# Splitting the first expert's weights inside the self-attention steps instead of in the routing search

## The chip, the cores and the metric

The kernel runs on one core of a Trainium2 chip (trn2). The metric is the device time of one launch in microseconds, in the median of several runs.

## What is computed

One layer of a perceiver-like network on x (16 sequences of 64 tokens, 256 features, 1,024 tokens in all), in three blocks, each added to x:

- cross-attention of x (after a layer norm) to a context of 16 x 256 rows, 8 heads, with layer norms around it and a GELU output projection
- causal self-attention, 16 heads of 16
- a feed-forward block with 8 experts of width 1,024, where each expert chooses its 256 tokens:

```python
S = jax.nn.sigmoid(xt @ Wg).T
G, I = jax.lax.top_k(S, k)
ex = xt[I]
hid = jax.nn.gelu(jnp.einsum('ekh,ehf->ekf', ex, W1) + b1[:, None, :], approximate=False)
out = (jnp.einsum('ekf,efh->ekh', hid, W2) + b2[:, None, :]) * G[..., None]
new_x = jnp.zeros_like(xt).at[I.reshape(-1)].add(out.reshape(-1, h))
```

All data is float32. The kernel gets the precision in the feed-forward products by writing each weight as a rounded high part and a low part (`high = round(w)`, `low = w - high`), and summing three products of the parts.

## The kernel before

The tokens go in eight tiles of 128 rows. `build` writes a program for each engine by hand; semaphores order them, and there is no scheduler: each engine runs its instructions in the order of the code. `schedule` (line 257) lays out eight steps of a stage on every engine: steps 0 and 1 written out, steps 2 to 5 as two passes of a hardware loop of two steps, steps 6 and 7 written out; `after` names functions that run behind a step.

The stages are cross-attention (`xattn_step`), self-attention (`attn_step`), the routing search, and the experts (`ffn_step`).

A self-attention step n works on several tiles at once. TensorE does the scores of tile n, transposes the normalised rows `hh` of tile n-2 (line 575), `z1` of tile n+1 (line 536) and `ao` of tile n-1, projects q and k of tile n+1 (line 545), and so on. VectorE begins the step with `z_ffn` (hh, line 954) and `z_attn` (z1, line 897; the profile cuts its name to z), then takes the maxima of the scores (lines 905, 906), makes the residual and its statistics, writes the block-diagonal keys (line 914) and ends with the residual of tile n-1 (`f_veps`, line 949) and the normalised output. GpSimd writes the second half of the block-diagonal keys (`block_keys_low`, line 1482), computes `a_rstd` (line 1490) and a bias add (line 1493), and last, as soon as `f_veps` is there, `f_rstd` (line 1490 again), for which VectorE's next hh waits through `fr_set`. ScalarE copies and exponentiates, and its step ends with two copies of transposed probabilities (line 1255); the next begins with the copy of hT (line 1251).

The routing search finds each expert's 256th largest gate bit by bit. VectorE counts over all gates (line 1012), compares (1014), TensorE adds the votes (646), VectorE updates thresholds and bases (lines 1016, 1020, 1023, 1024), eight rounds. Then VectorE builds one-hot rows (line 1057), TensorE turns them into token numbers, and GpSimd gathers the tokens of each expert from `h_dram` (line 1533).

The weights of experts 0 and 1 are loaded by SP in front of the self-attention, into `w1[u]` and `w2[u]`; those of expert e+2 follow once expert e's low parts are signalled (`w1l_set`, `w2l_set`). Before the change, expert 0's parts are made in the search: ScalarE copies the high parts (`w1_high`, line 1314, `w2_high`, line 1318) behind the last gates; GpSimd, once its gate columns are stored in `info` (lines 1521 to 1524), subtracts for the low parts:

```python
w1_low(0, 0, range(4)).then_inc(w1l_set, 1)
pool.wait_ge(w2h_set, 1)
g.tensor_tensor(w2_l[0][:, :, :], w2[0][:, :, :], w2_h[0][:, :, :].bitcast(FP32), ALU.subtract).then_inc(w2l_first, 1)
```

The SBUF tiles of the experts lie over the region `early`, which holds what only the attention needs: `arena` (nine slots of 8 KB a partition: x, x_base, wo_out, x2, x2b, prob, probT, bdk, aprob), then wq to wo, and more. In the order of slots, before the change these are w1_h of both experts' buffers, w1_l, w2_h, w2_l and `rest`.

Of the kernel before, what the change touches and what calls it, by code (L numbers as in the profile page):

```python
# [5 lines left out]
FP32 = mybir.dt.float32  # L6
ALU = mybir.AluOpType
# [3 lines left out]
P = 128  # L11
# [3 lines left out]
DK = D // P  # L15
# [5 lines left out]
E, FF, CAP = 8, 1024, 256  # L21
NT = PAIRS
# [4 lines left out]
F32R = mybir.dt.float32r  # L27
I32 = mybir.dt.int32
U32 = mybir.dt.uint32
FC = FF // P  # L30
# [11 lines left out]
def build(nc, t, h_dram, out):  # L42
    ctx = ExitStack()
    with ctx:
        def sb(name, shape, dt=FP32):
            return ctx.enter_context(nc.sbuf_tensor(name, shape, dt))

        def sem(name):
            return ctx.enter_context(nc.semaphore(name))
# [24 lines left out]
        with ExitStack() as early:  # L74
            def first(name, shape, dt=FP32):
                return early.enter_context(nc.sbuf_tensor(name, shape, dt))
# [3 lines left out]
            bdq = first("bdq", [P, 2, 4, P])  # L80
            ctxT_h, ctxT_l = (first(n, [P, DK, 2 * SK], F32R) for n in ("ctxT_h", "ctxT_l"))
            wv_h, wv_l = (first(n, [P, DK, D], F32R) for n in ("wv_h", "wv_l"))
        w1_h, w1_l, w2_h, w2_l = ([sb(f"w{k}_{u}", [P, c, 2048 // c], F32R) for u in range(2)]
                                  for k, c in (("1_h", DK), ("1_l", DK), ("2_h", FC), ("2_l", FC)))
        rest = sb("rest", [P, FC, CAP])
        hid_h, hid_l = (sb(n, [P, FC, CAP], F32R) for n in ("hid_h", "hid_l"))
        exT_h, exT_l = (sb(n, [P, DK, CAP], F32R) for n in ("exT_h", "exT_l"))
        hot = sb("hot", [P, NT, CAP], BF16)

# [88 lines left out]
        w1 = [shared[:, 4 * u:4 * u + 2, :].rearrange("p c n -> p (c n)").rearrange("p (c n) -> p c n", c=DK) for u in range(2)]  # L178
        w2 = [shared[:, 4 * u + 2:4 * u + 4, :].rearrange("p c n -> p (c n)").rearrange("p (c n) -> p c n", c=FC) for u in range(2)]
# [27 lines left out]
        ro_set, zo_set, on_set, xb_set = sem("ro_set"), sem("zo_set"), sem("on_set"), sem("xb_set")  # L207
# [19 lines left out]
        w1_in, w2_in = ([sem(f"w{k}_in{u}") for u in range(2)] for k in (1, 2))  # L227
        b2_in = [sem(f"b2_in{u}") for u in range(2)]
        w1h_set, w1l_set, w2h_set, w2l_set, hidh_set, hidl_set, exh_set = (sem(n) for n in (
            "w1h_set", "w1l_set", "w2h_set", "w2l_set", "hidh_set", "hidl_set", "exh_set"))  # L230
# [5 lines left out]
        ex_in = [[sem(f"ex_in{u}_{q}") for q in range(2)] for u in range(2)]  # L236
        y_out = [sem(f"y_out{q}") for q in range(2)]
        gate_col_set, info_step = sem("gate_col_set"), sem("info_step")
        up_mm, down_mm, yb_set, y_set, kept_set, w2l_first = (sem(n) for n in (
            "up_mm", "down_mm", "yb_set", "y_set", "kept_set", "w2l_first"))  # L240


        AO = bank[6][:, 0:AH * (AD + 1)].rearrange("p (h e) -> p h e", h=AH)
# [8 lines left out]
        def schedule(step, loop, after={}):  # L252

            for n in range(2):
                step(n, n % 2, n + 1, True, n > 0, True, False)
                after.get(n, lambda: None)()
            with loop(1, 3) as i:  # L260
                step(2 * i, 0, i + 1, True, True, True, True)
                step(2 * i + 1, 1, i + 2, True, True, True, True)
            after.get(NT - 3, lambda: None)()
            for n in range(NT - 2, NT):
                step(n, n % 2, (n + 1) // 2 + 1, n < NT - 1, True, False, True)
                after.get(n, lambda: None)()
# [477 lines left out]
        def _(dve):  # L744
# [381 lines left out]
            find(1, 1)  # L1126
            evac_exT(0)

            dve.wait_ge(w2l_first, 1)
            dve.sem_inc(w2l_set, 1)  # L1130
            schedule(ffn_step, dve.Fori)

# [1 line left out]
        def _(act):  # L1134
            for s in (wo_set, hT_set):
                act.sem_inc(s, 1)
            a = nc.scalar
# [83 lines left out]
            def gelus(first, last_):  # L1221

                act.wait_ge(wo_set, last_ + 1)
                for n in range(first, last_):
                    a.activation(wo_out[:, n, :], wo_out[:, n, :], ACT.Gelu).then_inc(gelu_set, 1)


            def evac_z1T(m):
                act.wait_ge(z1T_mm, m + 1)
                a.copy(z1T[:, :, :], R[0][:, 0:D].rearrange("p (c n) -> p c n", c=DK)).then_inc(z1T_set, 1)  # L1230

            def evac_sq(m):
                act.wait_ge(qk_mm, m + 1)
                at_least(act, bdk_low_set, m)
                a.activation(skT[:, :], R[1][:, 3 * P:4 * P], ACT.Identity, bias=bqk[:, 1, 1:2])
                for g in range(2):
                    last = a.activation(sqT[:, g, :], R[1][:, g * P:(g + 1) * P], ACT.Identity, bias=bqk[:, 0, g:g + 1])  # L1237
                last.then_inc(sqT_set, 1)

            def attn_exp(n, g):  # L1240
                act.wait_ge(amax_step, 4 * n + 2 * g + 2)
                hs = slice(8 * g, 8 * g + 8)
                a.activation(aprob[:, hs, :], aprob[:, hs, :], ACT.Exp, scale=ASCALE).then_inc(aexp_set, 1)

            def evac_aoT(n):
                act.wait_ge(aoT_mm, n + 1)
                a.copy(aoT[:, :, :], X[:, 0:D].rearrange("p (c n) -> p c n", c=DK)).then_inc(aoT_set, 1)

            def evac_hT(n):
                act.wait_ge(hT_mm, n + 1)  # L1250
                a.copy(hT[:, :, :], R[1][:, 0:D].rearrange("p (c n) -> p c n", c=DK)).then_inc(hT_set, 1)

            def evac_aprobT(n, g):
                act.wait_ge(apT_mm, 2 * n + g + 1)
                a.copy(aprobT[:, 4 * g:4 * g + 4, :], PT[g][:, :].rearrange("p (k n) -> p k n", k=4)).then_inc(apT_set, 1)

            def attn_step(n, u, load, proj, post, ahead, second):
                if second:
                    evac_hT(n - 2)
                if proj:  # L1260
                    evac_z1T(n + 1)
                if post:
                    evac_aoT(n - 1)
                attn_exp(n, 0)
                attn_exp(n, 1)
                if proj:
                    evac_sq(n + 1)
                evac_aprobT(n, 0)
                evac_aprobT(n, 1)

            def attn_last():

                act.wait_ge(lg_set, NT - 2 + 1)
                a.activation(gate_row[:, 0:(NT - 2) * P], gate_row[:, 0:(NT - 2) * P], ACT.Sigmoid)
                act.sem_inc(passed, 1)
                evac_aoT(NT - 1)
                evac_hT(NT - 2)
                evac_hT(NT - 1)
# [6 lines left out]
            def xattn_last():  # L1285
                act.wait_ge(onT_mm, NT + 1)
                a.copy(onT[:, :, :], X[:, D:2 * D].rearrange("p (c n) -> p c n", c=DK)).then_inc(onT_set, 1)
                evac_wo(NT - 1, X)

            schedule(attn_step, act.Fori, {0: xattn_last, 1: lambda: gelus(NT - 1, NT)})  # L1290
            attn_last()


# [18 lines left out]
            def w1_high(e, u, turn):  # L1312
                act.wait_ge(w1_in[u], 16 * turn)
                a.copy(w1_h[u][:, :, :], w1[u][:, :, :]).then_inc(w1h_set, 1)

            def w2_high(e, u, turn):
                act.wait_ge(w2_in[u], 16 * turn)
                a.copy(w2_h[u][:, :, :], w2[u][:, :, :]).then_inc(w2h_set, 1)
# [4 lines left out]
                at_least(act, y_out[q], 16 * (e - 1))  # L1323
                a.activation(y[u][q][:, :], yb[:, q, :], ACT.Identity, scale=g_out[u][:, q:q + 1]).then_inc(y_set, 1)  # L1324

            w1_high(0, 0, 1)
            w2_high(0, 0, 1)
            w1_high(1, 1, 1)
            act.wait_ge(b1_in, 16)

# [23 lines left out]
        def _(pool):  # L1354
            g = nc.gpsimd
# [132 lines left out]
            def link_pow(dst, src, ready, value, done):  # L1488
                pool.wait_ge(ready, value)
                g.tensor_tensor(dst[:, :], src[:, :], minus_half[:, 0:1], ALU.pow).then_inc(done, 1)  # L1490

            def bias_residual(m):
                g.tensor_tensor(x2b[:, bass.ds(m, 1), :], x2[:, bass.ds(m, 1), :],
                                bo[:, :].rearrange("p (a n) -> p a n", a=1), ALU.add).then_inc(x2b_set, 1)

            def attn_step(n, u, load, proj, post, ahead, second):
                if proj:
                    block_keys_low(n + 1)
                if ahead:
                    link_pow(a_rstd, a_veps, a_step, 4 * n + 12, ar_set)  # L1500
                    bias_residual(n + 2)
                if post:
                    link_pow(f_rstd, f_veps, x3_step, 4 * n, fr_set)

            def attn_last():
                link_pow(f_rstd, f_veps, x3_step, 4 * NT, fr_set)
# [2 lines left out]
            schedule(xattn_step, pool.Fori)  # L1509
            rstd_out(NT - 1)  # L1510
            norm_out(NT - 1)
            schedule(attn_step, pool.Fori)
            attn_last()


# [31 lines left out]
            def w1_low(e, u, quarters):  # L1547
                pool.wait_ge(w1h_set, e + 1)
                for k in quarters:
                    cols = slice(k * FF // 4, (k + 1) * FF // 4)  # L1550
                    last = g.tensor_tensor(w1_l[u][:, :, cols], w1[u][:, :, cols], w1_h[u][:, :, cols].bitcast(FP32),  # L1551
                                           ALU.subtract)
                return last

            w1_low(0, 0, range(4)).then_inc(w1l_set, 1)
            pool.wait_ge(w2h_set, 1)
            g.tensor_tensor(w2_l[0][:, :, :], w2[0][:, :, :], w2_h[0][:, :, :].bitcast(FP32), ALU.subtract).then_inc(w2l_first, 1)
            for u in range(2):
                pool.wait_ge(h_out[u], 16 * NT // 2 + 16)
                pool.wait_ge(x3_out[u], 16 * NT // 2 + 16)  # L1560
# [49 lines left out]
```

## Time and profile before

| | us |
|---|---|
| runs of the kernel before: median (lowest to highest of 3) | 417.0 (415.55 to 420.4) |
| the profiled execution's own time | 417.4 |
| span of the profiled execution (first to last instruction) | 415.5 |
| TensorE busy | 350.2 |
| VectorE busy | 296.9 |
| ScalarE busy | 212.3 |
| GpSimd busy | 209.8 |

Busy times are of one engine each and overlap. Times in the timeline are microseconds from the span's start. PE is TensorE, DVE VectorE, ACT ScalarE, POOL GpSimd, SP the engine that issues the plain DMAs. The profile cuts numbers and buffers from names: `w_l` is w1_l or w2_l, `arena` any of its slots.

### The profile page before, as it was taken

To read this page: it belongs to the slowest core of one execution; us is meant where nothing else is said; L and a number is where in the kernel's file an instruction comes from. 1 tells how busy PE (TensorE), PEld (TensorE's weight loads), DVE (VectorE), ACT (ScalarE), POOL (GpSimd) and SP (SyncE) were. 2 spreads that over 40 slices of the span, in tenths; PEclk is the share of its full clock that TensorE was granted. 3 is DMA by queue.
4 is the path that set the end of the run, shared out by engine and by line. 5 is a ranking of instruction groups with operands and counts; after the bars stand their busy time and mean duration, and the time that the engine had idled before them with its cause. 6 is when DMAs were issued, how large, how long until landed. Compare 5 with 4: busy or idle time off the path is not lost.

```text
span 415.5 us, 8791 instructions
## 1 busy us (share of the span) xinstructions
PE 350.2 (84%) x3015; PEld 273.4 (66%) x3015; DVE 296.9 (71%) x798; ACT 212.3 (51%) x418; POOL 209.8 (51%) x236
## 2 busy tenths in 40 slices
PE   5779699999999989889999994106898998989993
PEld 2646567767686756556666652103798997979992
DVE  3548988787877778888889874985686575674550
ACT  2136354544655834646454445400288784883760
POOL 3475835445254524334444421732639977777722
PEclk9799999999999999999999999555699998996998
DMA  8830113031600000480000001020408676765222
GB/s 253 278 91 13 52 50 103 2 103 52 181 0 0 0 2 2 151 280 28 28 25 25 25 27 50 3 101 13 139 18 250 172 213 176 194 199 137 39 25 25
DMA packets 28078, 36.62 MB, mean 88 GB/s; under 512 B 2448, under 2 KB 23440, under 8 KB 28048
## 3 DMA queue, kind: packets, MB, share of 16 engines
q1 hardware_dynamic: 24976, 32.03, 24.4%
q0 software_dynamic: 3072, 4.20, 5.6%
q8 instruction: 18, 0.29, 0.3%
q14 instruction: 12, 0.10, 0.1%
HBM read 32.03 MB, written 4.19 MB: 87 GB/s over the span
## 4 chain that ended last, share of the span: by engine, by line
PE 54%; DVE 16%; DMA 11%; ACT 7%; issue 6%; POOL 4%; POOLq 1%; SPq 0%; DVEq 0%; ACTq 0%
PE bank L419 6%; DMA ex<-h_dram,tok 6%; PE bank L387 5%; DMA out<-y,tok_out 4%; PE bank L545 3%; PE bank L528 3%; PE bank L444 3%; PE bank L362 3%; PE bank L717 3%; DVE over L1012 2%; PE bank L718 2%; PE bank L719 2%; PE bank L430 2%; PE bank L363 2%; PE bank L364 2%
## 5 line engine op out<-in xcount | busy, mean ns | idle before, releaser
L1339 ACT ACTIVATE hid_h<-bank,b 128x256 fp32r<-128x256 f32 x64 | 32.5, 508 | 36.1 <-PE bank L704 36.0
L1551 POOL TENSOR_TENSOR w_l<-shared,w_h 128x512 fp32r<-128x512 f32 x32 | 43.3, 1699 | 0.0
L1082 DVE TENSOR_TENSOR hid_l<-bank,hid_h 128x512 fp32r<-128x512 f32 x32 | 22.1, 691 | 27.6 <-ACT bank L1340 27.6
L1533 POOL DMA_INDIRECT ex<-h_dram,tok x16 | 23.5, 1470 | 34.1 <-issue 16.5
L717 PE MATMUL bank<-w_h,hid_h 128*128 128x256 f32 x128 | 38.7, 302 | 0.4 <-DVE hid_l L1082 0.3
L1144 ACT ACTIVATE arena<-arena,nmx 128x256 f32<-128x256 f32 x64 | 29.1, 503 | 19.1 <-DVE nmx L794 18.8
L1482 POOL TENSOR_TENSOR arena<-skT,head_rows 128x512 f32<-128x512 f32 x16 | 20.3, 1291 | 34.9 <-ACT sqT L1237 34.9
L718 PE MATMUL bank<-w_l,hid_h 128*128 128x256 f32 x128 | 37.8, 295 | 0.0
L719 PE MATMUL bank<-w_h,hid_l 128*128 128x256 f32 x128 | 37.7, 294 | 0.0
L702 PE MATMUL bank<-exT_h,w_h 128*128 128x256 f32 x128 | 37.2, 290 | 0.2 <-DVE exT_l L1075 0.2
L703 PE MATMUL bank<-exT_l,w_h 128*128 128x256 f32 x128 | 37.0, 289 | 0.0
L704 PE MATMUL bank<-exT_h,w_l 128*128 128x256 f32 x128 | 37.0, 289 | 0.0
L1544 POOL DMA_INDIRECT out<-y,tok_out x16 | 25.4, 1585 | 19.9 <-ACT y L1324 17.5
L419 PE MATMUL bank<-shared,bdq 128*64 128x256 f32 x256 | 32.8, 388 | 2.8 <-DVE bdq L783 2.0
L387 PE MATMUL bank<-shared,wk 128*128 128x512 f32 x64 | 31.8, 622 | 1.2 <-DVE shared L777 1.2
L1340 ACT ACTIVATE bank<-bank,b 128x256 f32<-128x256 f32 x64 | 30.9, 482 | 0.0
L791 DVE TENSOR_SCALAR arena<-bank 128x512 f32<-128x512 f32 x32 | 22.0, 687 | 8.7 <-PE bank L419 8.4
L717 PEld LDWEIGHTS bank<-w_h,hid_h 128*128 128x128 f32 x128 | 26.0, 203 | 0.8 <-DVE hid_l L1082 0.5
L718 PEld LDWEIGHTS bank<-w_l,hid_h 128*128 128x128 f32 x128 | 26.1, 204 | 0.0
L719 PEld LDWEIGHTS bank<-w_h,hid_l 128*128 128x128 f32 x128 | 26.1, 204 | 0.0
L702 PEld LDWEIGHTS bank<-exT_h,w_h 128*128 128x128 f32 x128 | 25.3, 198 | 1.1 <-DVE exT_l L1075 1.1
L362 PE MATMUL bank<-wv_h,ctxT_h 128*128 128x256 f32 x64 | 20.2, 316 | 6.3 <-DVE ctxT_l L826 3.9
(226 smaller groups left out, 988.0 us busy)
## 6 DMA issues: line engine op xcount, KB each, us to landing
shared<-in_w SPq DMA_DIRECT2D x16, 1024.0 KB, 7.4
shared<-in_ctx SPq DMA_DIRECT2D x8, 512.0 KB, 3.6
shared<-in_ctxT SPq DMA_DIRECT2D x8, 512.0 KB, 4.2
b<-in_b SPq DMA_DIRECT2D x8, 128.0 KB, 4.0
out<-x SPq DMA_DIRECT2D x8, 128.0 KB, 1.7
h_dram<-hh SPq DMA_DIRECT2D x8, 128.0 KB, 1.7
arena<-in_x SPq DMA_DIRECT2D x1, 768.0 KB, 8.5
sw<-in_sw SPq DMA_DIRECT2D x1, 768.0 KB, 5.6
```

The lines of the kernel that those rows point to most:

```text
L362: mm(to, ctxT_h[:, c, keys], wv_h[:, c, :], start=(c == 0), stop=False)
L387: last = mm(R[g][:, :], wk[:, c, g * P:(g + 1) * P], zT[:, c, :], start=(c == 0), stop=(c == DK - 1))
L419: last = mm(S[p % 2][64 * b:64 * b + 64, j * SK:(j + 1) * SK], bdq[:, h // 4, h % 4, 64 * b:64 * b + 64], kT[:, h // 4, b * SK:(b + 1) * S ...
L702: mm(to, w1_h[u][:, c, cols], exT_h[:, c, :], start=(c == 0), stop=False)
L703: mm(to, w1_h[u][:, c, cols], exT_l[:, c, :], start=False, stop=False)
L704: last = mm(to, w1_l[u][:, c, cols], exT_h[:, c, :], start=False, stop=(c == DK - 1))
L717: mm(to, hid_h[:, f, cols], w2_h[u][:, f, :], start=(f == 0), stop=False)
L718: mm(to, hid_h[:, f, cols], w2_l[u][:, f, :], start=False, stop=False)
L719: last = mm(to, hid_l[:, f, cols], w2_h[u][:, f, :], start=False, stop=(f == FC - 1))
L1339: a.activation(hid_h[:, f, :], features, ACT.Gelu, bias=bias)
L1340: last = a.activation(features, features, ACT.Gelu, bias=bias)
L1551: last = g.tensor_tensor(w1_l[u][:, :, cols], w1[u][:, :, cols], w1_h[u][:, :, cols].bitcast(FP32), ALU.subtract)
```

## The change

Expert 0's parts are made in self-attention steps 2 to 5, a quarter of w1 (256 of 1,024 columns, both halves of the rows) and a quarter of w2 in each. ScalarE copies the two quarters at the end of its step and counts them in `w1hq_set` and `w2hq_set`; GpSimd subtracts behind `f_rstd`, at the end of its step, and counts in `w1lq_set` and `w2lq_set`. The old signals (`w1h_set`, `w2h_set`, `w1l_set`) are given once behind the loop; VectorE gives `w2l_set` where it did. Since the parts are now written while the attention runs, the tiles are laid out anew, so that w1_h, w1_l, w2_h of expert 0 lie over x, prob and probT, w2_l of expert 0 over wq to wo, and hid_h and hid_l over bdk and aprob. ScalarE waits for the last use of x (`xb_set`) and for both loads before step 2.

```diff
-        w1_h, w1_l, w2_h, w2_l = ([sb(f"w{k}_{u}", [P, c, 2048 // c], F32R) for u in range(2)]
-                                  for k, c in (("1_h", DK), ("1_l", DK), ("2_h", FC), ("2_l", FC)))
+        halves = {}
+        for name, c in (("1_h0", DK), ("1_h1", DK), ("1_l1", DK), ("2_h1", FC), ("2_l1", FC), ("1_l0", DK), ("2_h0", FC)):
+            halves[name] = sb(f"w{name}", [P, c, 2048 // c], F32R)
+        hid_h, hid_l = (sb(n, [P, FC, CAP], F32R) for n in ("hid_h", "hid_l"))
+        halves["2_l0"] = sb("w2_l0", [P, FC, 2048 // FC], F32R)
+        w1_h, w1_l, w2_h, w2_l = ([halves[f"{k}{u}"] for u in range(2)] for k in ("1_h", "1_l", "2_h", "2_l"))
         rest = sb("rest", [P, FC, CAP])
-        hid_h, hid_l = (sb(n, [P, FC, CAP], F32R) for n in ("hid_h", "hid_l"))
...
-            dve.wait_ge(w2l_first, 1)
+            dve.wait_ge(w2lq_set, 4)
             dve.sem_inc(w2l_set, 1)
...
                 evac_aprobT(n, 0)
                 evac_aprobT(n, 1)
+                if second and ahead:
+                    split_high(n - 2)
+
+            def split_high(k):
+
+                cols, rows = bass.ds(k * (FF // 4), FF // 4), bass.ds(k * 2, 2)
+                a.copy(w1_h[0][:, :, cols], w1[0][:, :, cols]).then_inc(w1hq_set, 1)
+                a.copy(w2_h[0][:, rows, :], w2[0][:, rows, :]).then_inc(w2hq_set, 1)
+
+            def split_begin():
+                act.wait_ge(xb_set, NT)
+                act.wait_ge(w1_in[0], 16)
+                act.wait_ge(w2_in[0], 16)
+
+            def split_end():
+                act.wait_ge(w2hq_set, 4)
+                act.sem_inc(w1h_set, 1)
+                act.sem_inc(w2h_set, 1)
...
-            schedule(attn_step, act.Fori, {0: xattn_last, 1: lambda: gelus(NT - 1, NT)})
+            def attn_second():
+                gelus(NT - 1, NT)
+                split_begin()
+
+            schedule(attn_step, act.Fori, {0: xattn_last, 1: attn_second, NT - 3: split_end})
...
-            w1_high(0, 0, 1)
-            w2_high(0, 0, 1)
             w1_high(1, 1, 1)
...
                 if post:
                     link_pow(f_rstd, f_veps, x3_step, 4 * n, fr_set)
+                if second and ahead:
+                    split_low(n - 2)
+
+            def split_low(k):
+
+                cols, rows = bass.ds(k * (FF // 4), FF // 4), bass.ds(k * 2, 2)
+                pool.wait_ge(w1hq_set, k + 1)
+                g.tensor_tensor(w1_l[0][:, :, cols], w1[0][:, :, cols], w1_h[0][:, :, cols].bitcast(FP32),
+                                ALU.subtract).then_inc(w1lq_set, 1)
+                pool.wait_ge(w2hq_set, k + 1)
+                g.tensor_tensor(w2_l[0][:, rows, :], w2[0][:, rows, :], w2_h[0][:, rows, :].bitcast(FP32),
+                                ALU.subtract).then_inc(w2lq_set, 1)
+
+            def split_end():
+                pool.wait_ge(w1lq_set, 4)
+                pool.sem_inc(w1l_set, 1)
...
-            schedule(attn_step, pool.Fori)
+            schedule(attn_step, pool.Fori, {NT - 3: split_end})
...
-            w1_low(0, 0, range(4)).then_inc(w1l_set, 1)
-            pool.wait_ge(w2h_set, 1)
-            g.tensor_tensor(w2_l[0][:, :, :], w2[0][:, :, :], w2_h[0][:, :, :].bitcast(FP32), ALU.subtract).then_inc(w2l_first, 1)
```

In GpSimd's program, the first of the loop's two self-attention steps reads in a row before the change as follows (`arena<-skT` are the block-diagonal keys, `ISA` is a wait by itself, x2 stands for two in a row):

```order
L1482 TENSOR_TENSOR arena<-skT,head_rows 128x512 x2
L1489 ISA
L1490 TENSOR_TENSOR a_rstd<-a_veps,minus_half 128x1
L1493 ISA
L1493 REGISTER_ALU
L1493 TENSOR_TENSOR arena<-arena,bo 128x256
L1490 TENSOR_TENSOR f_rstd<-f_veps,minus_half 128x1
L1480 REGISTER_ALU
```

and in the change so, from a_rstd to the next step's keys:

```order
L1515 TENSOR_TENSOR a_rstd<-a_veps,minus_half 128x1
L1518 ISA
L1518 REGISTER_ALU
L1518 TENSOR_TENSOR arena<-arena,bo 128x256
L1515 TENSOR_TENSOR f_rstd<-f_veps,minus_half 128x1
L1535 REGISTER_ALU
L1536 ISA
L1536 TENSOR_TENSOR w_l<-shared,w_h 128x2x256
L1539 ISA x2
L1539 TENSOR_TENSOR w_l<-shared,w_h 128x512
L1505 REGISTER_ALU
L1507 TENSOR_TENSOR arena<-skT,head_rows 128x512 x2
```

The two quarters (`w_l`, of w1 and of w2) stand between f_rstd and the next keys, the first with a register step and one wait in front of it.

In GpSimd's program of the routing search, from the info columns to the first gathers, there stands before:

```order
L1522 TENSOR_TENSOR g_rest<-gate,info 128x64
L1523 CAST info<-g_rest 128x8x8
L1524 TENSOR_TENSOR info<-g_rest,info 128x8x8
L1551 TENSOR_TENSOR w_l<-shared,w_h 128x2x256 x4
L1557 TENSOR_TENSOR w_l<-shared,w_h 128x2048
L1533 DMA ex_0<-h_dram,tok_0 128x256
L1533 DMA ex_1<-h_dram,tok_1 128x256
```

and in the change:

```order
L1563 TENSOR_TENSOR g_rest<-gate,info 128x64
L1564 CAST info<-g_rest 128x8x8
L1565 TENSOR_TENSOR info<-g_rest,info 128x8x8
L1574 DMA ex_0<-h_dram,tok_0 128x256
L1574 DMA ex_1<-h_dram,tok_1 128x256
```

The five subtractions have left this place.

## Rows read from the trace of the kernel before

**Rows 1.** The chain that ended last, share of the span by engine.
```profile
PE 54%; DVE 16%; DMA 11%; ACT 7%; issue 6%; POOL 4%; POOLq 1%; SPq 0%; DVEq 0%; ACTq 0%
```

**Rows 2.** Stretches: us, then PE, PEld, DVE, ACT, POOL busy, clock, DMA share, GB/s.
```profile
196.00:206.00 10.00, 9.74 (x87) 6.79 (x87) 8.99 (x26) 4.11 (x11) 4.30 (x5) 1.00 0.08 28
255.50:281.00 25.50, 4.17 (x21) 3.04 (x22) 20.98 (x57) 8.80 (x10) 10.97 (x9) 0.55 0.14 48
```

**Rows 3.** Timeline of the search: start, duration, engine, line, operation, operands, count.
```profile
262.22 1.27 DVE L1012 TENSOR_SCALAR_CACHE_REDUCE over<-gate_hi,thr 128x1024 bf16<-128x1024 bf16 x1
...
264.18 4.94 POOL L1551 TENSOR_TENSOR w_l<-shared,w_h 128x512 fp32r<-128x512 f32 x4
...
264.24 1.23 DVE L1024 TENSOR_TENSOR base<-base,delta 128x1 int32<-128x1 int32 x1
...
266.90 1.01 DVE L1016 TENSOR_TENSOR older<-base,offs 128x1 int32<-128x1 int32 x1
...
268.01 1.12 DVE L1023 TENSOR_TENSOR thr<-older,delta 128x1 int32<-128x1 int32 x1
...
269.08 4.49 POOL L1557 TENSOR_TENSOR w_l<-shared,w_h 128x2048 fp32r<-128x2048 f32 x1
...
270.63 2.96 DVE L1016 TENSOR_TENSOR older<-base,offs 128x1 int32<-128x1 int32 x1
...
273.96 1.28 DVE L1012 TENSOR_SCALAR_CACHE_REDUCE over<-gate_row,thr 128x1024 bf16<-128x1024 f32 x1
...
275.35 0.15 DVE L1016 TENSOR_TENSOR older<-base,offs 128x1 int32<-128x1 int32 x1
...
276.17 1.28 DVE L1012 TENSOR_SCALAR_CACHE_REDUCE over<-gate_row,thr 128x1024 bf16<-128x1024 f32 x1
```

**Rows 4.** The chain in order of time, in the search: start, us, what.
```profile
270.71 2.87 DVE older L1016
```

**Rows 5.** Timeline of ScalarE behind the gates.
```profile
257.39 1.90 ACT L1314 CAST w_h<-shared 128x2048 fp32r<-128x2048 f32 x1
...
297.86 0.47 ACT L1339 ACTIVATE hid_h<-bank,b 128x256 fp32r<-128x256 f32 x1 [33.47 <-PE bank L704]
```

**Rows 6.** Timeline, start of a self-attention step; brackets: idle before, and its releaser.
```profile
203.04 0.55 POOL L1490 TENSOR_TENSOR f_rstd<-f_veps,minus_half 128x1 f32<-128x1 f32 x1 [0.68 <-DVE f_veps L949]
...
203.62 0.41 DVE L954 TENSOR_SCALAR hh<-x,f_negmean,f_rstd 128x256 f32<-128x256 f32 x1
203.95 0.41 DVE L897 TENSOR_SCALAR z<-arena,a_negmean,a_rstd 128x256 f32 x1
...
204.15 0.44 PE L575 MATMUL bank<-ident,hh 128*128 128x128 f32 x2
...
204.63 0.37 ACT L1251 COPY hT<-bank 128x256 f32<-128x256 f32 x1 [4.37 <-PE bank L575]
...
208.52 1.29 POOL L1482 TENSOR_TENSOR arena<-skT,head_rows 128x512 f32<-128x512 f32 x1 [4.94 <-ACT sqT L1237]
```

**Rows 7.** Timeline of VectorE and GpSimd at 182 and at 294 us.
```profile
181.88 0.73 POOL L1493 TENSOR_TENSOR arena<-arena,bo 128x256 f32<-128x256 f32 x1
182.02 0.75 DVE L897 TENSOR_SCALAR z<-arena,a_negmean,a_rstd 128x256 f32<-128x256 f32 x1
293.31 4.97 POOL L1551 TENSOR_TENSOR w_l<-shared,w_h 128x512 fp32r<-128x512 f32 x4
294.76 3.62 DVE L1057 TENSOR_SCALAR hot<-slot_ids,slot 128x256 bf16<-128x256 bf16 x1
```

**Rows 8.** TensorE: two idle gaps, and two stretches (us, PE busy, clock, DMA).
```profile
27.26 1.95 PE L419 MATMUL bank<-shared,bdq 128*64 128x256 f32 x16 [1.97 <-DVE bdq L783]
...
344.43 0.44 PE L690 MATMUL bank<-ident,ex 128*128 128x128 f32 x2 [2.38 <-DMA ex<-h_dram,tok]
...
346.70:350.10 3.40, 3.40 (x18) 0.51 0.43 124
350.10:353.50 3.40, 3.40 (x31) 1.00 0.25 77
```

More of the change, by code:

```diff
@@ L238, in build @@
         gate_col_set, info_step = sem("gate_col_set"), sem("info_step")
-        up_mm, down_mm, yb_set, y_set, kept_set, w2l_first = (sem(n) for n in (
-            "up_mm", "down_mm", "yb_set", "y_set", "kept_set", "w2l_first"))
+        up_mm, down_mm, yb_set, y_set, kept_set, w1hq_set, w2hq_set, w1lq_set, w2lq_set = (sem(n) for n in (
+            "up_mm", "down_mm", "yb_set", "y_set", "kept_set", "w1hq_set", "w2hq_set", "w1lq_set", "w2lq_set"))
         AO = bank[6][:, 0:AH * (AD + 1)].rearrange("p (h e) -> p h e", h=AH)
```

## Prediction

> **What bounds the kernel now.** I read the page's chain first, then the busy times of stretches, then the chain and the timeline inside the two stages that the change touches. Just over half of the chain that ended last is TensorE's work, and VectorE has the next share [rows 1]. But that is a mean over stages with different limits. In 10 us of the self-attention steps TensorE is busy for 9.74 us and VectorE for 8.99, so both are nearly full there and anything that is put between them shows. In the routing search (255.5 to 281 us) TensorE has 4.17 us of work and VectorE 20.98 of 25.5: the search is a chain of VectorE instructions, and there ScalarE and GpSimd have work that nobody in the search waits for [rows 2].
>
> The reader is to see a second thing in the search. Its rounds are equal work, eight times: one long count (line 1012), small integer steps around a vote. Undisturbed, a round takes 276.17 - 273.96 = 2.21 us. The three rounds between 262.22 and 273.96 took 11.74 us, so 11.74 - 3 x 2.21 = 5.11 us were lost. The rows say where: tensor-tensor steps on one element that cost 0.15 us undisturbed (as at 275.35) lasted 1.23, 1.01, 1.12 and 2.96 us. All four lie within GpSimd's splitting of expert 0's weights, which runs from 264.18 to 273.57 [rows 3], and the chain that ended last runs through the stretched steps [rows 4]. Each stretched step ends as a GpSimd instruction ends: 264.24 + 1.23 = 265.47 lies just behind 265.42, the end of the first of four quarters of 1.24 us, and 270.63 + 2.96 = 273.59 just behind 273.57, the end of the long one. So a GpSimd tensor-tensor in flight keeps such a VectorE instruction waiting until it is over.
>
> **Part 1, the splits leave the search: gain.** GpSimd's five instructions (4.94 + 4.49 us) are gone from the search. GpSimd's four short instructions on info stay, in front of the first stretched step. The four stretched steps give back 1.23 + 1.01 + 1.12 + 2.96 - 4 x 0.15 = 5.7 us of duration; by the starts of the rounds it is 5.11, since a late step also hides a little of the wait for the vote. Bounds 5.0 to 5.7; I take 5.1, the starts being what the chain sees. What is late next is the same VectorE chain at its undisturbed 2.21 us a round; nothing else takes over, because gather, one-hot and transposes follow that chain in series as before. ScalarE's two full-tile copies leave as well, 1.90 us each. They lay behind the last gate copy and before 33.47 us of idle time of ScalarE [rows 5]: worth nothing.
>
> **Part 2, ScalarE's quarters in four steps: nothing.** Each of steps 2 to 5 gets two copies of 512 columns. No row shows one of this form. A quarter of the 1.90 us copy [rows 5] is 0.48, and two of the 256-column copy of hT are 2 x 0.37 = 0.74 [rows 6]; so 1.0 to 1.5 us a step, and I take 1.0, the copy with the same operands being nearest. They stand at the end of ScalarE's step, before the copy of hT, in front of which ScalarE idles for 4.37 us [rows 6]. The cover holds even for the upper end, and for it to be gone that gap would have to shrink to a third. What is queued behind the first copy's waits (all halves of the first expert loaded, eight xb_set) is the rest of the attention on ScalarE; the loads are issued when the last cross-attention values are done and the last xb_set comes while step 0 runs, so I cost the wait at nothing.
>
> **Part 3, GpSimd's quarters in four steps: the loss.** By busy time this too is free: GpSimd idles 4.94 us between f_rstd and the next block-diagonal keys [rows 6], and the two quarters need 4.94/4 = 1.24 and about 4.49/4 = 1.12 us, 2.36 together [rows 3]. Behind them on GpSimd only those keys are queued, and they start only at 208.52. The cost lies on VectorE. The quarters stand right behind f_rstd (203.04 + 0.55 = 203.59), with waits that are up long before (ScalarE is free from 204.63 - 4.37 = 200.26 and its copies done 1.0 to 1.5 later). And f_rstd is what releases VectorE's hh at 203.62, with z behind it at 203.95: tensor-scalar instructions from SBUF to SBUF. TensorE takes hh at 204.15, with next to no slack, then z, then the whole q/k projection follows from z [rows 6].
>
> Would GpSimd's quarter stand in hh's way? The trace has the same pattern: at 181.88 GpSimd goes from a_rstd into the bias add without a gap, and VectorE's z, released by a_rstd, starts at 182.02 and lasts 0.75 us where it takes 0.41. It ends at 182.77, just behind the bias add (182.61). And at 294.76 a one-hot, a tensor-scalar of 256 elements too, lasts 3.62 us: it starts within the second of the four back-to-back w_l instructions (293.31 to 298.28, 1.24 each) and ends 0.1 us behind the last, without being let in at either seam between [rows 7].
>
> The Trainium skill, page "SBUF — State Buffer", section "SBUF: two separate sides", tells of one port pair that VectorE and GpSimd share as an exclusive lock for a whole instruction, taken by GpSimd's instructions and by VectorE's with two SBUF inputs or in a two-port mode. The rows agree on the kinds of instruction that wait; the last row goes further than one instruction. By the rule alone hh could be let in at the seam, which is the second rival below; without the rule the quarters would be free.
>
> So: GpSimd holds from 203.54 to 203.54 + 2.36 = 205.90; hh ends some 0.15 behind, at 206.05 instead of 204.03: 2.0 us late. z follows it at the old distance, the maxima and TensorE's transposes follow z, and since VectorE has but 1 us of idle time in 10, in bits between its own dependent instructions, and TensorE 0.26, all of it is carried to the next step. Even where hh is let in at the seam but z isn't, z ends about 2 us late. Four steps: 4 x 2.0 = 8.0 us. Bounds of one step: 0 (hh and z both get ahead of GpSimd's first quarter, no stall) and 2.3 us (0.2 more for slow hand-overs); I take 2.0, because it is what the one-hot row gives.
>
> **Part 4, the rest: nothing.** w1 of expert 2 is asked for as soon as SP leaves the attention loop and no longer behind the split; its consumer is tens of us away. w2_l of expert 0 is signalled by VectorE at the same place as before. The tiles change places only; no instruction reads or writes more.
>
> **Sum.** -5.1 + 8.0 = +2.9 us. The profiled execution took 417.4 us for a span of 415.5 (1.9 outside it), 0.4 above the median of 417.0. So 420.3 by the profiled run, 419.9 by the median; I say 420.0. About 1% (4.2 us) is what a measurement of this kernel can tell from no change, so this is within it.
>
> **Rivals.**
> VectorE first: hh and z reach the memory ahead of the quarter in each step, since f_rstd's release and the quarter's start are within 0.1 us. Then only the gain stands: 417.0 - 5.1 = 411.9, faster. It decides from the point where the quarter starts over 0.4 us behind f_rstd, by the waits and register steps in between. For it: on GpSimd there are such steps between them. Against: at 181.88 there was no gap, and GpSimd has 0.55 us of f_rstd to get past them. Chance 0.13.
> Let in at the seam: hh gets in after the first quarter and z slips through right behind it before the second starts. Then 203.54 + 1.24 + 0.15 = 204.93 for hh, 0.9 late: 4 x 0.9 = 3.6, net -1.5, 415.5 us. For it: the integer steps in the search were let in at such seams (265.47). Against: the one-hot row, the kin of hh. Chance 0.15.
> TensorE's clock: with hh 2 us late, TensorE stands still for about 2.1 us in each of four steps. After a gap of 2.38 us in front of 344.43 the granted clock was 0.51 from 346.7 to 350.1, with 18 matmuls in 3.4 us where the next 3.4 us had 31; a gap of 1.97 at 27.26 was followed by none [rows 8]. One such fall costs 3.4 x (1 - 18/31) = 1.4 us; in two to four of the steps 2.8 to 5.7, so 422.7 to 425.6. Chance 0.22: 2.1 lies between the two gaps, nearer to the harmless one.
>
> **How the numbers follow.** The forecast has 0.50, for 419 to 421.5 with the spread of the runs. Slower by over 1% (421.2 and more): all of the clock case but a little, 0.20, and a fifth of the forecast's, 0.10: 0.30. Faster by over 1% (below 412.8): most of the first rival, and a little for a larger gain than 5.1: 0.13. Within 1%: 0.57. The range takes in most of the first rival and most of the clock case: 412.5 to 424.5.
>
> **What would show it.** The search should run at 2.21 us a round with no stretched step, 5.1 us shorter. hh in steps 3 to 6 should last about 2.4 us instead of 0.41, and TensorE's transpose of hh should show an idle time of about 2 us; the steps should last 2 us longer, and stay at clock 1.00. hh at 0.41 us, or z alone stretched, would prove part 3 wrong; a granted clock below 1 in the attention would bring in the third rival; a search that is not shorter would prove part 1 wrong.

## The result, and the profile after

The forecast was 420.0 us. The changed kernel took 419.69 us in the median of 22 runs (417.34 to 423.38), the kernel before 416.81 in the median of 22 on the same chip (410.82 to 420.82): 2.9 us or 0.7% more. The ratio of the runs near each kernel's fastest is 1.0126 with a 95% interval of 1.0094 to 1.0158, more than the ratio of the medians (1.007), because 9 of the 22 runs of before lie over 1.5% above its fastest and do not count in it. In a repeat, told of below, the ratio was 1.0076 (1.0043 to 1.0108). So the change is slower by 0.7 to 1.3%, at the edge of what was called no change. The profiled execution has a span of 418.7 us, where before had 415.5.

The search first. Here are the five stretches that matter in the changed kernel, in the columns of [rows 2]: four self-attention steps, each from one hh (steps 3 to 6) to the next, and the search from its first count to its last step (`lead`):

```profile
202.78:215.55 12.77, 11.09 (x86) 8.00 (x84) 10.97 (x26) 6.75 (x13) 6.97 (x8) 0.87 0.07 22
215.55:226.95 11.40, 10.07 (x86) 6.82 (x88) 10.63 (x25) 5.15 (x12) 6.64 (x8) 1.00 0.07 23
226.95:238.51 11.56, 9.90 (x86) 6.72 (x84) 10.78 (x25) 5.15 (x12) 6.81 (x8) 1.00 0.07 23
238.51:249.93 11.42, 9.78 (x86) 6.63 (x84) 9.80 (x21) 4.11 (x10) 5.57 (x5) 1.00 0.08 25
264.64:282.57 17.93, 3.28 (x16) 2.33 (x16) 15.22 (x57) 3.25 (x3) 1.74 (x4) 0.50 0.14 56
```

And here are, in the kernel before, the four steps together and the search:

```profile
203.62:242.81 39.19, 38.03 (x336) 26.73 (x332) 34.70 (x96) 17.68 (x41) 15.96 (x18) 1.00 0.08 28
257.51:280.54 23.03, 3.28 (x16) 2.33 (x16) 20.76 (x57) 6.85 (x5) 10.97 (x9) 0.51 0.14 47
```

The search lasted 23.03 us; now 17.93, so 5.10 us have gone. The grouped instructions of VectorE in it say why: the seven steps of the line that lasted 1.01 and 2.96 us in [rows 3] now have a mean of 150 ns.

```profile
L1021 DVE TENSOR_TENSOR older<-base,offs 128x1 int32<-128x1 int32 x7 | 1.0, 150 | 0.0
```

The timeline shows the clean round. From one count to the next it is 273.77 - 271.55 = 2.22 us, with the tensor-tensor steps at 0.15:

```profile
271.55 1.28 DVE L1017 TENSOR_SCALAR_CACHE_REDUCE over<-gate_hi,thr 128x1024 bf16<-128x1024 bf16 x1
...
272.95 0.15 DVE L1021 TENSOR_TENSOR older<-base,offs 128x1 int32<-128x1 int32 x1
...
273.58 0.15 DVE L1029 TENSOR_TENSOR base<-base,delta 128x1 int32<-128x1 int32 x1
273.77 1.28 DVE L1017 TENSOR_SCALAR_CACHE_REDUCE over<-gate_row,thr 128x1024 bf16<-128x1024 f32 x1
```

Then the steps. Before, the four of them took 39.19 us together, 9.80 each. Now they take 47.15: three of 11.40 to 11.56 and a first one of 12.77, so 7.96 us more. Where a step loses is at its start; this is the timeline there, the place of [rows 6], with what GpSimd now does:

```profile
202.20 0.55 POOL L1515 TENSOR_TENSOR f_rstd<-f_veps,minus_half 128x1 f32<-128x1 f32 x1 [0.69 <-DVE f_veps L954]
...
202.71 1.27 POOL L1536 TENSOR_TENSOR w_l<-shared,w_h  x1
202.78 1.35 DVE L959 TENSOR_SCALAR hh<-x,f_negmean,f_rstd 128x256 f32<-128x256 f32 x1
203.94 1.32 POOL L1539 TENSOR_TENSOR w_l<-shared,w_h  x1
204.06 1.35 DVE L902 TENSOR_SCALAR z<-arena,a_negmean,a_rstd 128x256 f32 x1
...
204.19 0.44 PE L580 MATMUL bank<-ident,hh 128*128 128x128 f32 x2 [0.81 <-DVE hh L959]
...
204.66 0.37 ACT L1256 COPY hT<-bank 128x256 f32<-128x256 f32 x1 [4.21 <-PE bank L580]
205.33 0.68 DVE L910 TENSOR_REDUCE amx<-bank 128x8 f32<-128x512 f32 x1
...
205.46 0.44 PE L541 MATMUL bank<-ident,z 128*128 128x128 f32 x2 [0.84 <-DVE z L902]
```

Read it in pairs, each GpSimd quarter with the VectorE instruction behind it. GpSimd's first quarter starts 0.07 us ahead of hh; hh ends at 204.13, 0.15 behind it. The second quarter starts 0.12 us ahead of z; z ends at 205.41, 0.15 behind that one. Both last 1.35 us where they took 0.41. In the other three steps it is the same but for one hh of 1.19 us, whose quarter had started 0.24 ahead of it. The maxima (line 910), which came 0.65 us behind the start of hh, now come 2.55 behind it: 1.9 us late, and 1.73 to 1.9 in the other three steps. TensorE waits twice, 0.81 and 0.84 us, for two transposes that it had without a wait; in the other three steps the first wait is 0.26 to 0.58 us and the second 0.83. GpSimd's busy time over the step is only 6.6 to 7.0 of 11.4 to 12.8 us: it has time enough, and still does the harm.

Why is the first of the four 1.3 us longer than the rest? Its granted clock is 0.87 over the step. TensorE alone, just behind its two waits (us, PE busy, clock, DMA share, GB/s):

```profile
206.20:209.75 3.55, 3.51 (x19) 0.58 0.02 5
```

Of the two levels, 1.2 and 2.4 GHz, it stood at the lower for most of this stretch. In the chain that ended last the work has moved from TensorE's share to GpSimd and to "issue" (time in which an engine waited for nothing that the profile shows); the share of VectorE is the same as in [rows 1]:

```profile
PE 43%; DVE 16%; issue 13%; DMA 11%; POOL 9%; ACT 6%; POOLq 1%; SPq 0%; DVEq 0%; ACTq 0%
```

The two balances, +7.96 and -5.10, make +2.86. The spans differ by 3.2. What is left, 0.34 us, is the net of two other differences between these two executions: all that lies ahead of the four steps was 0.84 us shorter, and what lies behind the search 1.17 longer (136.13 us instead of 134.96). Both are less than the spread between two runs of one kernel.

### The profile page after: what moved, and what is told of

The parts are those of the page before. It is cut to its first block, busy times and chain, and to the rows that moved or that the text cites. A ratio compares the mean times of both kernels' runs of the same rounds, so it can differ in the third digit from the quotient of the medians.

```text
span 418.7 us, 8830 instructions
## 1 busy us (share of the span) xinstructions
PE 352.0 (84%) x3015; PEld 275.2 (66%) x3015; DVE 297.3 (71%) x798; ACT 213.1 (51%) x424; POOL 209.6 (50%) x239
## 4 chain that ended last, share of the span: by engine, by line
PE 43%; DVE 16%; issue 13%; DMA 11%; POOL 9%; ACT 6%; POOLq 1%; SPq 0%; DVEq 0%; ACTq 0%
PE bank L424 6%; DMA ex<-h_dram,tok 6%; PE bank L392 5%; DMA out<-y,tok_out 4%; PE bank L449 3%; PE bank L367 3%; PE bank L722 3%; POOL arena L1507 3%; DVE over L1017 2%; PE bank L723 2%; PE bank L724 2%; PE bank L435 2%; PE bank L369 2%; PE bank L368 2%; PE bank L402 2%
## 5 line engine op out<-in xcount | busy, mean ns | idle before, releaser
L1592 POOL TENSOR_TENSOR w_l<-shared,w_h 128x512 fp32r<-128x512 f32 x28 | 38.3, 1757 | 0.0
L424 PE MATMUL bank<-shared,bdq 128*64 128x256 f32 x256 | 33.9, 398 | 2.8 <-DVE bdq L788 2.0
L392 PE MATMUL bank<-shared,wk 128*128 128x512 f32 x64 | 30.2, 594 | 1.2 <-DVE shared L782 1.2
L1390 POOL TENSOR_TENSOR c_rstd<-c_veps,minus_half 128x4 f32<-128x4 f32 x8 | 8.2, 1028 | 34.1 <-DVE c_veps L772 34.1
```

Of the source, the lines that this page charges most:

```text
L392: last = mm(R[g][:, :], wk[:, c, g * P:(g + 1) * P], zT[:, c, :], start=(c == 0), stop=(c == DK - 1))
L424: last = mm(S[p % 2][64 * b:64 * b + 64, j * SK:(j + 1) * SK], bdq[:, h // 4, h % 4, 64 * b:64 * b + 64], kT[:, h // 4, b * SK:(b + 1) * S ...
```

## The experiments

The theory: a GpSimd tensor-tensor in flight holds up VectorE's hh and z (tensor-scalar, SBUF to SBUF), and that alone costs what the search gives back. The rivals: the loss comes from ScalarE's copies or from the new layout; from the port but by a price for each step rather than by length; or from a waiting GpSimd queue. The first four kernels ran on one chip (before there: 418.16), the last four on another (before there: 416.45). Each excerpt is a difference against the change.

### Quarters behind z

```diff
             def split_low(k):
+                pool.wait_ge(z1_set, k + 5)
                 pool.wait_ge(w1hq_set, k + 1)
```

> GpSimd waits for VectorE's z of the step before it starts its two quarters; nothing else is changed against the change. If VectorE's hh and z stand still only because a quarter is running when they start, both are back at 0.41 us, the four steps are short again, the search keeps its gain, and the kernel is 5.1 us faster than before: about 411.7. If the loss comes from ScalarE's copies, from the new places of the tiles or from TensorE's clock, it stays at about 419.7. If the quarters then stretch the tensor-tensor steps behind the maxima, a part of the loss is back: 413 to 415.

Measured: 412.74 us (411.6 to 415.95), ratio to before 0.9875 (0.9831 to 0.9919), span 410.2. The timeline of the same place:

```profile
200.63 0.41 DVE L959 TENSOR_SCALAR hh<-x,f_negmean,f_rstd 128x256 f32<-128x256 f32 x1
200.96 0.41 DVE L902 TENSOR_SCALAR z<-arena,a_negmean,a_rstd 128x256 f32 x1
...
201.28 0.68 DVE L910 TENSOR_REDUCE amx<-bank 128x8 f32<-128x512 f32 x1
...
201.66 1.27 POOL L1537 TENSOR_TENSOR w_l<-shared,w_h  x1 [1.07 <-DVE z L902]
202.00 0.69 DVE L911 TENSOR_TENSOR arena<-bank,amx 128x512 f32<-128x512 f32 x1
202.60 0.68 DVE L910 TENSOR_REDUCE amx<-bank 128x8 f32<-128x512 f32 x1
...
202.89 1.27 POOL L1540 TENSOR_TENSOR w_l<-shared,w_h  x1
203.32 0.69 DVE L911 TENSOR_TENSOR arena<-bank,amx 128x512 f32<-128x512 f32 x1
203.93 0.52 DVE L893 TENSOR_TENSOR arena<-arena  x1
```

and the four steps and the search as stretches:

```profile
200.63:239.81 39.18, 37.05 (x332) 26.71 (x332) 34.80 (x96) 20.73 (x47) 26.01 (x26) 1.00 0.08 28
255.50:273.43 17.93, 3.27 (x16) 2.33 (x16) 15.23 (x56) 3.25 (x3) 1.74 (x4) 0.50 0.13 53
```

The same GpSimd work in the same steps costs nothing once it starts 1.1 us later, 1.03 us behind the start of hh and no longer 0.07 ahead of it: 39.18 us as before, and the gain of the search is whole. The quarters now lie beside the maxima and subtractions (lines 910, 911), which read the scores from PSUM, and those keep their 0.68 and 0.69 us. The next instruction that has both inputs in SBUF (line 893) meets the last bit of the second quarter in two of the steps and takes 0.51 or 0.52 us instead of 0.42, which does not show in the sum. So it is not GpSimd's work as such, nor the layout, nor ScalarE, but which VectorE instruction stands beside it. This is also the better version: see the repeat at the end.

### ScalarE's half alone

```diff
-                if second and ahead:
-                    split_low(n - 2)
...
+            w1_low(0, 0, range(4)).then_inc(w1l_set, 1)
+            pool.wait_ge(w2h_set, 1)
+            g.tensor_tensor(w2_l[0][:, :, :], w2[0][:, :, :], w2_h[0][:, :, :].bitcast(FP32), ALU.subtract).then_inc(w2lq_set, 1)
```

> ScalarE's quarters stay in the four steps and the tiles lie as in the change, but GpSimd makes all of expert 0's low parts in the search as before. If ScalarE's copies and the places cost nothing: the time of before, 416.8, with the search's four stretched integer steps back. If they are part of the loss: above 418.

Measured: 418.43 us (415.02 to 422.26), ratio 0.9992 (0.9958 to 1.0025). The four steps take 39.19 us, to the hundredth what they took before, with ScalarE's copies and the new layout in place; and the search is stretched as in [rows 3]:

```profile
265.92 1.01 DVE L1021 TENSOR_TENSOR older<-base,offs 128x1 int32<-128x1 int32 x1
...
269.65 2.96 DVE L1021 TENSOR_TENSOR older<-base,offs 128x1 int32<-128x1 int32 x1
```

Parts 2 and 4 of the prediction, at nothing each, are thereby measured, within 0.3% of the time.

### The low parts by ScalarE

```diff
                 a.copy(w2_h[0][:, rows, :], w2[0][:, rows, :]).then_inc(w2hq_set, 1)
+                a.copy(w1_l[0][:, :, cols], w1[0][:, :, cols]).then_inc(w1lq_set, 1)
+                a.copy(w2_l[0][:, rows, :], w2[0][:, rows, :]).then_inc(w2lq_set, 1)
...
-                if second and ahead:
-                    split_low(n - 2)
```

> The low parts of expert 0 are not the differences but plain copies that ScalarE makes, four copies a step instead of two, and GpSimd has no quarters at all, so expert 0's products are not those of the reference. If only GpSimd's part costs: hh and z at 0.41 us and 5.1 us faster than before, 411.7, the same as with GpSimd waiting for z. If work on ScalarE in these steps costs, the steps get longer by up to 1.2 us each, 413 to 416.5.

The kernel leaves out the subtraction, so its products are not the reference's. Measured: 412.07 us (410.05 to 413.65), ratio 0.9826 (0.9789 to 0.9862). The steps take 39.18 us, hh and z 0.41. Even four copies a step, of 0.62 us each, leave ScalarE idle ahead of hT: 2.29 us in most steps, and 1.01 in the one that also loads a table:

```profile
214.57 0.37 ACT L1256 COPY hT<-bank 128x256 f32<-128x256 f32 x1 [1.01 <-PE bank L580]
```

With no GpSimd quarters at all the kernel is as fast as with quarters behind z, within the spread. The loss in the steps is all GpSimd's.

### One quarter a step instead of two

```diff
-                pool.wait_ge(w2hq_set, k + 1)
-                g.tensor_tensor(w2_l[0][:, rows, :], w2[0][:, rows, :], w2_h[0][:, rows, :].bitcast(FP32),
-                                ALU.subtract).then_inc(w2lq_set, 1)
...
+            pool.wait_ge(w2h_set, 1)
+            g.tensor_tensor(w2_l[0][:, :, :], w2[0][:, :, :], w2_h[0][:, :, :].bitcast(FP32), ALU.subtract).then_inc(w2lq_set, 1)
```

> Only w1's quarter is subtracted in each of the four steps; w2's low part is made whole in the search as before, right behind info. With one GpSimd instruction in the way hh should last 1.35 us and z 0.41, so a step is 0.9 us late (3.6 in four) instead of 1.9; the search loses what one instruction of 4.5 us costs, 2 to 3 of the 5.1 us. Sum: +3.6 - 5.1 + 2.5 = +1.0, 417.8. If a GpSimd instruction held VectorE for as long as GpSimd has anything to do, hh would be held for one quarter as well, so this doesn't differ; if the price were per step and not per instruction, the steps would stay 1.9 late: 421.5.

Measured: 420.37 us (417.83 to 424.22), ratio 1.0041 (1.0007 to 1.0074). In the steps it went as expected: one quarter, one late instruction.

```profile
203.26 1.26 POOL L1536 TENSOR_TENSOR w_l<-shared,w_h  x1
203.33 1.34 DVE L959 TENSOR_SCALAR hh<-x,f_negmean,f_rstd 128x256 f32<-128x256 f32 x1
204.60 0.40 DVE L902 TENSOR_SCALAR z<-arena,a_negmean,a_rstd 128x256 f32 x1
```

The four steps take 42.30 us, 3.11 more than before (3.6 expected), at clock 1.00. The search missed: 2 to 3 us of loss were expected of the subtraction of w2 alone, and it lost 22.24 - 17.93 = 4.31. The timeline shows the whole of it in one instruction:

```profile
266.99 4.51 POOL L1594 TENSOR_TENSOR w_l<-shared,w_h 128x2048 fp32r<-128x2048 f32 x1
267.06 4.46 DVE L1029 TENSOR_TENSOR base<-base,delta 128x1 int32<-128x1 int32 x1
```

A step on one element started 0.07 us behind the start of a GpSimd instruction of 4.51 us and ended 0.02 us behind its end. Before, VectorE's step came 1.55 us into the like instruction and lasted 2.96 [rows 3]. What one long GpSimd instruction costs hangs on when the first instruction that can wait arrives, up to its full length.

### The pair with fixed addresses

hh was let in between two quarters. Was that because GpSimd's sequencer had a wait and registers to work off there? Here ScalarE makes the low parts, by copies that leave out the subtraction, and GpSimd subtracts the same pair of quarters in each step, with all its waits ahead and nothing between the two.

```diff
+                cols, rows = slice(0, FF // 4), slice(0, 2)
+                pool.wait_ge(pair_set, k + 1)
+                pool.wait_ge(w1lq_set, k + 1)
+                pool.wait_ge(w2lq_set, k + 1)
...
-                                ALU.subtract).then_inc(w1lq_set, 1)
-                pool.wait_ge(w2hq_set, k + 1)
+                                ALU.subtract)
...
+                                ALU.subtract).then_inc(pair_set, 1)
```

> What happens where two GpSimd instructions follow each other. In the change GpSimd's sequencer has address and wait instructions between the two quarters. Here all waits stand ahead of the pair and the pair has fixed addresses (the first quarter of each tile in all four steps; the low parts are otherwise copies made by ScalarE, so expert 0's products are not the reference's): nothing stands between the two. If VectorE is let in wherever a GpSimd instruction ends, hh and z last 1.35 us each as in the change, and the time is that of the change, 419.7. If it is let in only where GpSimd's next instruction isn't yet at hand, hh lasts 2.4 us and z 0.41, as in the prediction; z is late by the same 1.9 us, so the time differs little, 419.7 to 421.

Measured: 418.0 us (416.98 to 419.63), ratio 1.006 (1.003 to 1.009); the change on the same chip had 1.0076. hh and z last as they do in the change:

```profile
199.88 1.27 POOL L1541 TENSOR_TENSOR w_l<-shared,w_h 128x512 fp32r<-128x512 f32 x1
199.95 1.35 DVE L959 TENSOR_SCALAR hh<-x,f_negmean,f_rstd 128x256 f32<-128x256 f32 x1
201.11 1.31 POOL L1543 TENSOR_TENSOR w_l<-shared,w_h 128x512 fp32r<-128x512 f32 x1
201.22 1.35 DVE L902 TENSOR_SCALAR z<-arena,a_negmean,a_rstd 128x256 f32 x1
```

The four steps take 47.31 us, the first of them 12.95 at clock 0.87. So hh is let in at the seam (the place where one GpSimd instruction ends and the next begins) without sequencer work there, and why the one-hot of [rows 7] was not let in at two such seams stays open.

### Halved quarters

```diff
-                g.tensor_tensor(w1_l[0][:, :, cols], w1[0][:, :, cols], w1_h[0][:, :, cols].bitcast(FP32),
-                                ALU.subtract).then_inc(w1lq_set, 1)
+                for c in range(2):
+                    last = g.tensor_tensor(w1_l[0][:, c, cols], w1[0][:, c, cols], w1_h[0][:, c, cols].bitcast(FP32),
+                                           ALU.subtract)
+                last.then_inc(w1lq_set, 1)
```

(and w2 in the same way, by rows).

> The same work in four GpSimd instructions of 256 columns a step instead of two of 512, each with address instructions ahead of it. If hh and z each wait for the instruction that runs when they start, hh lasts about 0.75 us and z about as long, together 0.7 us late and not 1.8: 4 x 1.1 = 4.4 us less than the change, about 415.3. If they wait until GpSimd has nothing left, or if what counts is GpSimd's total work, the steps are as late as in the change, 419.7 or more.

Measured: 413.86 us (410.56 to 418.71), ratio 0.9919 (0.9882 to 0.9956). The same bytes in instructions of half the length:

```profile
200.00 1.46 POOL L1537 TENSOR_TENSOR w_l<-shared,w_h  x2
200.07 0.81 DVE L959 TENSOR_SCALAR hh<-x,f_negmean,f_rstd 128x256 f32<-128x256 f32 x1
200.80 0.81 DVE L902 TENSOR_SCALAR z<-arena,a_negmean,a_rstd 128x256 f32 x1
```

The four steps together:

```profile
200.07:241.82 41.75, 38.30 (x334) 26.78 (x336) 37.63 (x95) 20.84 (x47) 27.34 (x34) 1.00 0.08 26
```

hh waits for one instruction and z for the next, and both waits are now 0.4 us instead of 0.94. The four steps take 41.75 us, 2.56 more than before (2.8 expected), at clock 1.00; with the 5.10 of the search that makes 2.5 us less than before, and the median is 2.6 under it. The price is by the length of the instruction that is met, and not by the work that GpSimd does.

### The change and the better version again

The unaltered change, and the kernel of the first experiment.

> The change itself, unaltered, beside the others on one chip: 1.007 of before, with hh and z at 1.35 us each in steps 3 to 6. If TensorE's clock fell by chance in the profile of the change, in the step at 206 us, this profile may show it in another step or not at all.

> GpSimd waits for VectorE's z before its quarters, as in the first run of that form, now on the same chip as the change: 0.985 to 0.99 of before and about 7 us faster than the change. If the first run's gain was the chip's, it is gone here.

Measured on the same chip: the change 419.3 us (416.65 to 420.96), ratio 1.0076; quarters behind z 410.93 us (410.14 to 412.01), ratio 0.9889 (0.9841 to 0.9937). On both chips the version with the wait beats the kernel before, by 1.1 to 1.3%, and on this one it is 8.4 us under the change; its four steps take 39.19 us and its search 17.93.

In the change's profile hh and z last 1.35 us again (one hh 1.18), and the four steps take 47.35. But the long one is now the third (12.82 us against 11.39 to 11.72). TensorE in two stretches of it:

```profile
216.00:226.00 10.00, 8.18 (x78) 1.00 0.04 13
226.00:236.00 10.00, 8.35 (x46) 0.83 0.08 26
```

The fall of the clock is part of the change's price: it came once in four steps in each of the three profiles in which hh and z both meet a whole quarter (the change twice, and the pair), but it is not tied to one step. What decides the step, no run shows.

## Why the prediction came out so

**Part 1, the gain: right.** 5.1 us were said, 5.10 measured (23.03 to 17.93), by the starts of the rounds; taking 5.7, the durations, would have been too much. Nothing took over as the bound of the search.

**Part 2, ScalarE's quarters: right.** The copies take 0.62 us each, 1.24 a step, between the two ends of 1.0 and 1.5, though not the 1.0 that was taken, and lie ahead of an idle time in front of the copy of hT that is still 2.37 to 4.21 us long in the four steps.

**Part 3, the loss: the mechanism right, its course wrong.** That a quarter right behind f_rstd stands in the way of hh, and that GpSimd's idle time is no cover for it, came true. The step that failed is the one that read hh's fate off the one-hot of [rows 7]: that hh would last about 2.4 us, through both quarters, with z behind it at the old distance. hh was let in at the seam, at 1.35 us, and z then met the second quarter and took 1.35 more. The sum hardly noticed, because a clause beside the main reading covered it: z, from which the projection follows, ends behind the second quarter either way. By the maxima the delay is 1.9, 1.73, 1.9 and 1.89 us, where 2.0 was said; the pair of quarters lasted 2.55 us (202.71 to 205.26) and not 2.36, but z ended 0.15 behind it and not another 0.33 later. A part of it is won back within the step: the three steps at full clock have a mean of 11.46 us against 9.80, so 1.66 each and not 2.0. The fourth lost 1.31 more to the clock: 4 x 1.66 + 1.31 = 7.95, against the 8.0 of the sum. Two misses of opposite sign, the delay with its give-back (4 x 0.34 = 1.4) and the clock (1.3), cancel in it; that 420.0 came so close to 419.69 is luck to that extent.

The rule of the Trainium skill that was weighed there, page "SBUF — State Buffer", section "SBUF: two separate sides", an exclusive lock held for a whole instruction, is the better guide to hh than the one-hot row was: hh and z each wait for one instruction, in quarters (1.35 us) and in eighths (0.81), and the instructions with a PSUM input beside GpSimd keep their 0.68. The one-hot goes beyond it, and not by chance: in the change's profile it again starts in the second of four back-to-back instructions (295.32 to 300.32) and ends behind the last, and in the other profiles it lasts 3.63 to 3.98 us.

```profile
295.32 5.00 POOL L1592 TENSOR_TENSOR w_l<-shared,w_h 128x512 fp32r<-128x512 f32 x4
296.65 3.76 DVE L1062 TENSOR_SCALAR hot<-slot_ids,slot 128x256 bf16<-128x256 bf16 x1
```

So the row was read rightly, but hh, the same operation on as many columns in float32, is not its like.

**Part 4, the layout and the loads: right.** The layout was measured by the experiment with ScalarE's half alone: 418.43 against 418.16. The first weight load of expert 2 is issued 6.3 us earlier (263.06 instead of 269.34), and no price of it shows in the medians: the balances of the steps and the search, +2.86, are the whole of the difference of 2.9 us.

**The rivals.** VectorE first: false, the quarter started 0.07 us ahead of hh. The condition named for it, a start over 0.4 us behind f_rstd, is just what the wait for z brings about (1.07 us), and its gain of 5.1 us came with it: 5.4 under before on the first chip, 5.5 on the second. Let in at the seam: half of it came true, hh got in, but z did not slip through; the second quarter had started 0.12 us before z could. Its 415.5 was therefore too low. TensorE's clock: it fell, in one step, for 1.3 us, while the rival had it in two to four and the forecast in none. TensorE's wait was split in two, of 0.26 to 0.81 and of 0.83 us, and not one of 2.1, so the two gaps of [rows 8] from which its chance was read were not the case that came.

## What to carry to other kernels

An engine's idle time is no cover by itself: look at which VectorE instructions start while the new GpSimd instruction runs, and put it beside those that are not held (here those that read PSUM), with a wait for the last sensitive instruction ahead of it. Where that can't be, cut GpSimd's work into short instructions, since what is met waits for the one in flight. And when a forecast and a time agree, compare its terms one by one: here an error of 1.4 us and one of 1.3 lay under a sum that was right.

## What the chip showed that was not expected

- A VectorE tensor-scalar of 256 float32 columns is let in between two GpSimd tensor-tensors that stand back to back, even with nothing between them in the queue (1.35 us, then 1.35 for the next one); a tensor-scalar of the same width with a bf16 result waited through two such seams before ([rows 7], 3.62 us) and through two or three in every profile since (3.63 to 3.98). No run tells why.
- The length of the waiting instruction is no protection: one of 0.15 us lasted 4.46.
- Not every VectorE instruction that works in SBUF alone is held. In the search before, while GpSimd's quarters ran from 264.18 to 269.12, the count and the comparison kept the 1.28 and 0.16 us that they take in an undisturbed round:

```profile
265.51 1.28 DVE L1012 TENSOR_SCALAR_CACHE_REDUCE over<-gate_hi,thr 128x1024 bf16<-128x1024 bf16 x1
...
266.83 0.16 DVE L1014 TENSOR_SCALAR enough<-cnt 128x1 bf16<-128x1 f32 x1
```

- TensorE's granted clock fell (0.58 over 3.55 us) behind two waits close together (0.81 and 0.84 us in the change's profile), in one step of four in each of three profiles. The length of the waits does not tell the steps apart: in the repeat it fell in the third step, behind waits of 0.57 and 0.83, and not in the first, which had 0.80 and 0.83. With one such wait of 0.55 to 0.80 us a step, or two of at most 0.30, it stayed at 1.00 over all four.
